# Two expert stages and the attention's projection: routed tiles written out, experts' numbers fetched in fours, turns one group ahead, the shared bias moved, the result stored in pairs

### What does this kernel compute?

```python
def _L1_ffn_ref(x, gate_w, gate_b, sw1, sb1, sw2, sb2, rw1, rb1, rw2, rb2):   # 8 experts, 1 shared, top 2
    hs = einsum('bsd,ndf->nbsf', x, sw1) + sb1
    shared_out = einsum('nbsf,nfd->bsd', _swiglu(hs), sw2) + sb2.sum(0)
    probs = softmax(x @ gate_w + gate_b)
    topk_probs, topk_idx = top_k(probs, 2)
    cw = sum(one_hot(topk_idx, 8) * topk_probs[..., None], axis=2)
    out_e = einsum('ebsf,efd->ebsd', _swiglu(einsum('bsd,edf->ebsf', x, rw1) + rb1), rw2) + rb2
    return shared_out + einsum('ebsd,bse->bsd', out_e, cw)
...
x = x + 0.5 * _L1_ffn_ref(_layernorm(x), ...)
x = x + _L1_attn_ref(_layernorm(x), ...)          # ends with y @ w_proj.T + b_proj
x = x + 0.5 * _L1_ffn_ref(_layernorm(x), ...)
```

### Which lines change?

The steps of TensorE, ScalarE and VectorE are written out, with no loop. The owners' numbers are read by one call for four tiles, once, and kept for both uses. GpSimd adds half the shared bias in every second step from the fifth on, where it did so in the shared steps. In the second expert stage the result is stored two tiles at a time, where it was stored eight at a time up to the last eight. In the projection TensorE turns group g+1 ahead of multiplying group g. One preset (`ones_under(0)`) moves from the block that computes q, k and v to the one behind it.

```diff
@@ expert_ffn
-    AHEAD = 5
+    AHEAD, LOTS = 5, 4
-        def steps(eng, body):
-            for s in range(-2, RING):
-                body(0, s, False)
-            with eng.Fori(1, NT // RING - 1) as t:
-                for c in range(RING):
-                    body(t, c, False)
-            for s in range(NT - RING, NT + RING):
-                body(0, s, s >= NT)
-            with eng.Fori(1, (NS - NT) // RING - 1) as t:
-                for c in range(RING):
-                    body(t + NT // RING, c, True)
-            for s in range(NS - RING, NS + 2):
-                body(0, s, True)
-        def expert_of(eng, t, c, shared):
-            if common(t, c, shared):
-                return SHARED
-            q, r, i = at(t, c)
-            col = owner[0:1, i:i + 1] if isinstance(i, int) else owner[0:1, bass.ds(i, 1)]
-            return eng.value_load(col, min_val=0, max_val=EXPERTS - 1)
+        def experts_of(kind):
+            known = {}
+            def fetch(i):
+                if i < NT and i % LOTS == 0:
+                    known.update(enumerate(nc.values_load_multi_w_load_instructions(
+                        owner[0:1, i:i + LOTS], engines=(kind,), min_val=0, max_val=EXPERTS - 1)[1], i))
+            def expert(i):
+                return SHARED if i >= NT else known[i]
+            return fetch, expert
...
             @block.gpsimd
                 for s in range(NS):
-                    n = s - NT + 3
-                    if 0 <= n < TILES:
+                    n = s // 2 - 2
+                    if s % 2 == 0 and 0 <= n < TILES:
                         nc.gpsimd.tensor_tensor(ch.tile(n), ch.tile(n), half_b2[:, :], ALU.add).then_inc(biased, 1)
...
             @block.sync
-                def store(b, t0, t1):
-                    sp.wait_ge(summed, b * TPB + t1)
-                    sp.dma_start(out[b, t0 * P:t1 * P, :].rearrange("(n p) d -> p n d", p=P),
-                                 ch.X[:, b * TPB + t0:b * TPB + t1, :]).then_inc(ch.loaded_x, 16)
+                def store(n):
+                    b, k = n // TPB, n % TPB
+                    sp.wait_ge(summed, n + 2)
+                    sp.dma_start(out[b, k * P:(k + 2) * P, :].rearrange("(n p) d -> p n d", p=P),
+                                 ch.X[:, n:n + 2, :]).then_inc(ch.loaded_x, 16)
...
-                    if out is not None and n % TPB == YL and n > TPB:
-                        store(n // TPB - 1, 0, TPB)
+                    if out is not None and n % 2 == 0 and n >= 4:
+                        store(n - 4)
                 if out is not None:
-                    for k in range(0, TPB, 2):
-                        store(BATCHES - 1, k, k + 2)
+                    for n in range(TILES - 4, TILES, 2):
+                        store(n)
...
             @block.tensor
-                def step(t, c, shared):
-                    ahead = expert_of(pe, t, c + 1, shared) if exists(t, c + 1) else None
-                    if exists(t, c + 2):
-                        x_turn(t, c + 2, shared)
-                    if exists(t, c + 1):
-                        first(t, c + 1, ahead)
-                    behind = expert_of(pe, t, c - 1, shared) if exists(t, c - 1) else None
-                    if exists(t, c):
-                        h_turn(t, c)
-                    if exists(t, c - 1):
-                        second(t, c - 1, behind)
-                steps(pe, step)
+                fetch(0)
+                for i in range(-2, NS + 2):
+                    if exists(i + 2):
+                        x_turn(i + 2)
+                    if exists(i + 1):
+                        first(i + 1)
+                    fetch(i + 3)
+                    if exists(i):
+                        h_turn(i)
+                    if exists(i - 1):
+                        second(i - 1)
...
             @block.vector
-                    e = expert_of(dve, t, c, shared)
+                    u, e = i % 2, expert(i)
...
+                fetch(0)
+                for i in range(-2, NS + 2):
+                    if exists(i):
+                        bias(i)
+                    if exists(i - 1):
+                        h_lo(i - 1)
+                    if exists(i):
+                        gate(i)
+                    if exists(i - 2):
+                        result(i - 2)
+                    fetch(i + 2)
+                    if exists(i + 2):
+                        x_lo(i + 2)
+                    if i - NT - AT_ADD >= 0:
+                        add_picked(i - NT - AT_ADD)

@@ causal_attention, the block of the output projection, TensorE
-                    def step(g, b, u):
+                    def turn(g):
+                        u = g % 2
                         pe.wait_ge(y_in, g + 1)
+                        if g >= 2:
+                            pe.wait_ge(o_stored, g - 1)
                         for c in range(DC):
                             for j in range(GT):
                                 last = nc.tensor.transpose(ps[:, 2 * u + c, j * P:(j + 1) * P],
                                                            y[:, u, j, c * P:(c + 1) * P], ch.ident[:, :])
                         last.then_inc(o_turned, 1)
+
+                    def project(g):
+                        u = g % 2
                         pe.wait_ge(o_stored, g + 1)
                         pe.wait_ge(added, g + 1)
...
-                    turns(pe, step)
+                    turn(0)
+                    for g in range(GROUPS):
+                        if g + 1 < GROUPS:
+                            turn(g + 1)
+                        project(g)
```

More of the change, by code:

```diff
@@ L1340, in expert_ffn, with exists @@
         XT, H1, HT, OUT = 0, 2, 4, 6
-        def at(t, c):
-            q, r = t + c // RING, c % RING
-            return q, r, q * RING + r
         def past(eng, s, v):
-            if not isinstance(v, int) or v > 0:
+            if v > 0:
                 eng.wait_ge(s, v)
-        def steps(eng, body):
-            for s in range(-2, RING):
-                body(0, s, False)
-            with eng.Fori(1, NT // RING - 1) as t:
-                for c in range(RING):
-                    body(t, c, False)
-            for s in range(NT - RING, NT + RING):
-                body(0, s, s >= NT)
-            with eng.Fori(1, (NS - NT) // RING - 1) as t:
-                for c in range(RING):
-                    body(t + NT // RING, c, True)
-            for s in range(NS - RING, NS + 2):
-                body(0, s, True)
[L1366 to L1370, removed]
-        def expert_of(eng, t, c, shared):
-            if common(t, c, shared):
-                return SHARED
-            q, r, i = at(t, c)
-            col = owner[0:1, i:i + 1] if isinstance(i, int) else owner[0:1, bass.ds(i, 1)]
-            return eng.value_load(col, min_val=0, max_val=EXPERTS - 1)
+        def exists(i):
+            return 0 <= i < NS
+        def experts_of(kind):
[7 more added lines that the diff above has]
+            return fetch, expert
         def of_expert(w, k, e, c):
@@ L1455, in _, with x_turn @@
                     load_picked(n)
-                    if out is not None and n % TPB == YL and n > TPB:
-                        store(n // TPB - 1, 0, TPB)
+                    if out is not None and n % 2 == 0 and n >= 4:
+                        store(n - 4)
                 if out is not None:
-                    for k in range(0, TPB, 2):
-                        store(BATCHES - 1, k, k + 2)
-                    sp.wait_ge(ch.loaded_x, 16 * (2 * BATCHES - 1 + TPB // 2))
+                    for n in range(TILES - 4, TILES, 2):
+                        store(n)
+                    sp.wait_ge(ch.loaded_x, 16 * (BATCHES + TILES // 2))
             @block.tensor
             def _(pe):
[L1465 to L1468, removed]
+                fetch, expert = experts_of(mybir.EngineType.PE)
+                def x_turn(i):
+                    q, r, u = i // RING, i % RING, i % 2
+                    if i >= NT:
                         pe.wait_ge(xs_in[r], (q - NT // RING) * 16 + 16)
@@ L1476, in x_turn, with first @@
                     last.then_inc(turned, 1)
-                def first(t, c, e):
-                    q, r, i = at(t, c)
-                    u = r % 2
+                def first(i):
+                    u, e = i % 2, expert(i)
                     pe.wait_ge(x_ok, i + 1)
@@ L1486, in first, with h_turn @@
                     last.then_inc(h1_ok, 1)
-                def h_turn(t, c):
-                    q, r, i = at(t, c)
-                    u = r % 2
+                def h_turn(i):
+                    u = i % 2
                     pe.wait_ge(h_ok, i + 1)
@@ L1496, in h_turn, with second @@
                     last.then_inc(h_turned, 1)
-                def second(t, c, e):
-                    q, r, i = at(t, c)
-                    u = r % 2
+                def second(i):
+                    u, e = i % 2, expert(i)
                     pe.wait_ge(hT_ok, i + 1)
```

(84 more changed lines are left out.)

### Where does the old version spend its time?

One profiled execution on the slowest core, in us unless ns is written; L12 is line 12 of the kernel. 1 busy time (PEld: TensorE's weight loads), 2 busy tenths in 40 slices (PEclk: granted clock), 3 DMA queues, 4 the chain that ended last, 5 costly groups with the idle time before them and its releaser, 6 DMA issues. The chain is left out here.

```text
span 2460.5 us, 39384 instructions
## 1 busy us (share of the span) xinstructions
PE 2036.1 (83%) x11363; PEld 1311.2 (53%) x11364; DVE 1790.0 (73%) x3602; ACT 953.0 (39%) x1886; POOL 904.4 (37%) x907
## 2 busy tenths in 40 slices
PE   2999997799998468889867799999999863788887
PEld 1666666666665246667655233333333442566675
DVE  7789874589886566668877776777777266566687
ACT  1222224222222523334456254555555444233344
POOL 2344442244443666655445100000000136555544
PEclk9999997999999679999979698999998875899999
DMA  4000001000001612223326444344421034222244
GB/s 167 1 0 0 0 1 33 20 1 0 0 0 52 190 43 81 79 79 103 129 68 178 57 66 57 43 65 66 65 43 24 1 98 144 64 79 77 77 127 157
DMA packets 116468, 156.00 MB, mean 63 GB/s; under 512 B 20822, under 2 KB 85628, under 8 KB 115836
## 3 DMA queue, kind: packets, MB, share of 16 engines
q1 hardware_dynamic: 99696, 112.83, 19.6%
q0 software_dynamic: 14400, 40.41, 5.2%
q10 hardware_dynamic: 2252, 1.29, 0.2%
HBM read 107.00 MB, written 47.20 MB: 63 GB/s over the span
## 5 line engine op out<-in xcount | busy, mean ns | idle before, releaser
L2019 DVE TENSOR_REDUCE t_nm<-ps 128x1 f32<-128x512 f32 (+3 forms) x768 | 390.8, 553 | 117.9 <-PE ps L2109 61.1
L2085 ACT ACTIVATE t_E<-ps 128x1024 f32<-128x1024 f32 (+3 forms) x384 | 295.8, 808 | 259.9 <-PE ps L2137 206.6
L1484 PE MATMUL ps<-m_w,m_xT 128*128 (+1 forms) x1248 | 351.3, 417 | 1.4 <-issue 1.2
L1484 PEld LDWEIGHTS ps<-m_w,m_xT 128*128 128x128 f32 x1248 | 224.9, 191 | 57.8 <-issue 5.1
L574 PE MATMUL ps<-wgT,f_xT 128*128 128x352 f32 x512 | 188.2, 516 | 37.0 <-DVE f_h L496 34.9
L538 POOL TENSOR_TENSOR f_h<-f_h,f_hmagic 128x704 f32<-128x704 f32 x64 | 108.1, 1689 | 292.7 <-DVE f_h L182 292.7
L2134 PE MATMUL ps<-t_Qs,t_Ks 98*128 98x512 bf16 (+3 forms) x768 | 206.5, 350 | 5.7 <-DMA t_Qs<-t_mT 4.7
L1504 PE MATMUL ps<-m_w,m_hT 128*128 (+1 forms) x1248 | 199.9, 296 | 0.7 <-DVE m_hT L1599 0.7
L2004 POOL COPY t_Va<-t_V 128x128 f32<-128x128 f32 x64 | 16.1, 295 | 501.5 <-DVE t_mp L2030 501.2
L608 PE MATMUL ps<-wdT,f_hT 128*128 128x256 f32 (+1 forms) x768 | 192.7, 393 | 7.4 <-DVE X L528 5.4
L1587 DVE TENSOR_TENSOR m_ab<-ps,m_b 128x512 f32<-128x512 f32 x208 | 143.1, 688 | 69.0 <-issue 53.8
(11 more groups left out here) (291 smaller groups left out, 3966.9 us busy)
## 6 DMA issues: line engine op xcount, KB each, us to landing
m_yl<-m_picked_out SPq DMA_DIRECT2D x64, 256.0 KB, 2.7
m_raw<-in_L_ffn_rw SPq DMA_DIRECT2D x48, 256.0 KB, 3.4
t_parts<-t_qkv_part SPq DMA_DIRECT2D x64, 192.0 KB, 2.9
t_Qs<-t_parts SPq DMA_DIRECT2D x96, 128.0 KB, 4.3
t_Ks<-t_parts SPq DMA_DIRECT2D x96, 128.0 KB, 6.8
m_rows<-m_xn SPq DMA_DIRECT2D x16, 512.0 KB, 4.4
m_xg<-m_rows SPq DMA_DIRECT2D x64, 128.0 KB, 2.6
m_b<-in_L_ffn_rb SPq DMA_DIRECT2D x2, 2048.0 KB, 7.3
```

The costliest lines, as they stand in the source:

```text
L1484: last = nc.tensor.matmul(ps[:, H1 + u, :], xT[:, u, kx, k, :], of_expert(w1, kw, e, k), start=n == 0, stop=n == 3 * DC - 1)
L2019: nc.vector.tensor_reduce(dst, ps[:, bank, 0:n], AX_X, ALU.max, negate=True).then_inc(emptied, 1)
L2085: nc.scalar.activation(E[:, s % NPB, :, 0:n], ps[:, bank:bank + 2, 0:n], ACT.Exp, scale=float(HD) ** -0.5).then_inc(e_ok, 1)
```

### What were the times without the change?

| what | value |
|---|---|
| time, median of 3 runs | 2446.0 us (2439.25 to 2450.85) |
| the profiled execution's own time | 2462.25 us |
| its span | 2460.5 us |
| mean granted TensorE clock | 0.91 |
| TensorE matmuls busy | 2036.1 us (83%) |
| VectorE busy | 1790.0 us (73%) |
| ScalarE, GpSimd busy | 953.0 us (39%), 904.4 us (37%) |
| DMA | 156.00 MB, mean 63 GB/s |
| instructions | 39384 |

### Did it help?

New time over old: 0.9753, so faster.

The changed kernel takes 2385.9 us (median of 4 runs, 2380.46 to 2390.97) where the kernel before takes 2447.6 us on the same chip: a ratio of 0.9753, with a 95% interval of 0.9718 to 0.9787, or 61.7 us less. The profiled execution took 2383.42 us, its span is 2381.7 us, 78.8 us under the span before; the two profiled executions lie 17 us further apart than the medians.

The account below looks back on a forecast made before the run. TensorE was taken as nearly the limit of a routed step, with a floor of 2.95 us. Savings of 42 + 10 + 8 = 60 us from 2446 us gave 2386 us, with a range of 2345 to 2418 us.

Parts of the forecast that it names:

- The routed steps' gain: Expert stages: one fetch for four steps and no loop take 0.3 us off each of about 140 routed steps, 42 us.
- The floor: Routed steps: matmuls and their weights' addresses stay, so TensorE's busy 2.95 us a step is the least possible.
- VectorE's fetches in slack: Routed steps: VectorE is busy 2.2 us a step and its own issue idle (24.9 and 18.3 us) sits in slack.
- The shared steps and the bias: Shared steps: VectorE sets 2.95 us; moving the bias frees GpSimd, which waits anyhow, so little is won.
- The way to the other side: Routed steps: fresh instructions and 2 us fetch stalls add 0.3 us a step, 42 us, giving 2470 us; slower: chance 0.05.
- The projection: Attention's output projection: turning one group ahead hides TensorE's 1.17 us wait for ScalarE's copy; 7 times 1.1 us, 8 us.
- The store: Second expert stage: storing in pairs replaces 1 MB transfers; TensorE's queue waited 9.8 us for shared rows; 10 us taken.

### Why was the prediction right on the time, and where it was wrong?

The forecast was 2386 us, with 42 us from the routed steps, 10 us from the store and 8 us from the projection. The median is 2385.9 us, 61.7 us under the kernel before. The main cause is the one named: the routed steps of the two expert stages went from 3.31 to 3.00 us, 45.3 us over both, because TensorE and VectorE, which had fetched an expert's number twice a step each, fetch four at once in every fourth step. With nearly all fetches left out of the kernel before, and its loops kept, the steps fell to 2.99 us, 46.2 us less.

**The routed steps' gain: right in size, 0.3 us a step forecast and 0.32 us measured.** It was read from the idle time by issue ahead of TensorE's turn, 0.36 us a step. Its two halves do not add up in any order. Written out but with a single number fetched at each use, the two stretches took 450.5 us, against 470.6 us before and 425.3 us after the change: 20 us for the loops, and 25 us more for fetching in fours. With the fetches left out first, it is 424.4 us in loops and 427.2 us written out: all for the fetches, and nothing for the loops. So the loops cost something only beside the fetches, and there a fetch also takes its address from the loop's counter; the runs do not tell the branch, the computed waits and the computed address apart. By the Trainium skill, Runtime: NRT & Kernel Launch, section Instruction fetch mechanics, a taken branch to instructions that are not at hand makes execution wait for their fetch, which is one reason to write code out. No such wait shows here: the looped kernel without fetches of numbers took 2.99 us a step with one packet of instructions in 190 us.

**The floor: wrong, and the step that failed.** The forecast said that the matmuls and their weights' addresses stay, so that 2.95 us, TensorE's busy time in a step, is the floor. With GpSimd's gathers replaced by plain loads of rows in order, issued by the sync engine, and everything else as changed, a routed step takes 2.66 us and the whole kernel 2334.1 us. TensorE's busy time a step fell from 2.95 to 2.74 us with the change and to 2.63 us without gathers, at a granted clock of 1.00 each time: part of what is recorded as work is not work that the step needs. What stopped the change at 3.00 us is the gathers. Every way of thinning the fetches runs into them: loops kept and fetches left out gave 212.3 and 212.1 us for the two stretches, written out and fetches left out 211.7 and 215.5 us, written out with fetches in fours 212.0 and 213.3 us. So without the fetches the loops could have stayed, while writing out alone brought 20 of the 45 us. That 2.95 us was near the truth is luck: the forecast had another reason for it.

**VectorE's fetches in slack: wrong in the letter.** The forecast held VectorE's own fetches for harmless. The fetch of four stops VectorE for 1.1 us and TensorE's next product for 0.8 us, one step in four. Moved behind the low part of x it only moved the wait, to ahead of TensorE's turn of h, and the steps took 3.03 us.

**The shared steps and the bias: right.** No gain was forecast; put back in the shared steps, the bias left the ratio at 0.9750 against 0.9753. In the routed steps VectorE's gate (L1560) now takes 0.92 us beside GpSimd's addition (L1400) and 0.43 us without it:

```profile
920.31 0.76 POOL L1400 TENSOR_TENSOR X<-X,m_half_b 128x256 f32<-128x256 f32 x1
920.44 0.92 DVE L1560 TENSOR_TENSOR m_ab<-m_ab 128x256 f32<-128x256 f32 x1 [0.15 <-ACT m_ab L1514]
...
923.15 0.43 DVE L1560 TENSOR_TENSOR m_ab<-m_ab 128x256 f32<-128x256 f32 x1 [0.15 <-ACT m_ab L1514]
```

That agrees with the Trainium skill, SBUF — State Buffer, section Who interferes with whom, by which a VectorE instruction with two inputs in SBUF contends with a GpSimd instruction that reads SBUF. The steps had room for it: with the bias back in the shared steps they took 3.05 us.

**The way to the other side: not taken.** Written-out steps that read fresh instructions, and fetches that stall both engines for 2 us, were to cost 0.3 us a step. The instruction queues did carry more packets, 20 against 2 in a routed stretch of 190 us, but looped and written-out steps without fetches took the same time, and the fetch of four stopped VectorE for 1.1 us only.

**The projection: right in its mechanism, too small.** The forecast took 1.1 us off each of 7 groups, the wait for ScalarE's copy. A group fell by 1.45 us, from 5.77 to 4.32 us, 1.33 of them between the start of the turn and that of the product. The first group, which the forecast did not price apart, fell by 3.3 us, 1.95 of them in its product, which ran at a granted clock of 0.60 before and of 0.87 after. Together it is 12 us, confirmed by putting the old order back (50.1 us against 38.0).

**The store: too large.** 10 us were forecast, out of TensorE's wait for the shared rows and the lower clock behind it. The traces of before and after differ by 7.8 us in that stretch, but kernels that all store in pairs spread over 7 us in it: the eight of them took 99.3 us on average, the three with the older store 102.5 us. With the store put back the wait was 9.6 us, where it was 9.8 us before and 7.5 us after, but the kernel written out with single fetches, which stores in pairs, had 11.3 us of it. Some 3 us is likely, and between 0 and 8 us is what can be said.

**The preset that moved: left out of the forecast.** GpSimd's memset of 3.51 us no longer stands in the block that computes q, k and v. The stretch around it took 120.6 us before and 116.7 to 118.0 us in all nine kernels with the preset moved: about 3 us.

The errors of 3 us in the steps, 4 in the projection, 3 in the preset and 2 or more in the store offset each other in part, and that the median agrees to 0.1 us is luck. Why the gathers hold the steps is open. GpSimd's own time explains it only in part: with the gathers, the scatters and the bias it was at work or in the short gaps between its instructions for 151 of 160 us, but with the bias in the shared steps it stood waiting for 33 of 160 us, in the changed kernel with that one part put back as in the looped kernel without fetches, and the steps were 3.05 and 2.99 us. The bytes moved do not explain it either, as the plain loads moved more of them in the same time (100 against 88 GB/s). Whether it is how a gather is issued, where its rows lie, or semaphores that arrive late was not tried.

### What carries over to other kernels?

An engine's busy time a step is no floor: where the next instruction comes late, recorded work stretches, and a step's shrank by a tenth here with the same 16 matmuls. When several waits are cured at once, leave each suspect out altogether before summing: here loops, fetches and gathers each looked like the cause. Without the fetches the steps ended at 3.0 us with loops or without, and leaving the gathers out of the changed kernel won as much again as all of the change did there (47 us beside 45). And look at the few steps behind a stage's last gather, load or fetch: they show for free what the step costs without it.

### What did the runs show of the hardware?

- Reading a number from SBUF into a register costs more the more are read at once: VectorE stood idle up to 0.7 us for one, up to 1.1 us for four and up to 2.8 us for eight, and a routed step with eights was 0.13 us slower than with fours.
- Indirect gathers of 128 rows of 1 KB, issued by GpSimd at 0.97 us each, lengthen the other engines' step by 0.33 us (3.00 against 2.66 us with plain loads from another engine), although in the steady steps no wait of TensorE for them is recorded.
- Writing out 104 steps on three engines raised the packets of instructions of queue q8 from 60 to 88 and of q14 from 60 to 74, and no wait could be tied to them.
